# Moving small work between engines and stages in an eight-layer kernel: maxima on GpSimd, spreads before sums, and the scan's preparation beside another mixture

### Which function is being tuned?

```
x = x + mamba(norm(x))           # both directions: in_proj, conv, silu, delta, scan over 16 states, out_proj
x = x + moe0(norm(x))            # 16 experts in 4 groups, top 2, plus shared expert
x = x + attention1(norm(x))      # 16 heads of 64, relative bias
x = x + lora1(norm(x))           # 8 low-rank experts, top 2
x = x + attention2(norm(x))      # 16 heads of 8, rope, causal           (a2)
x = x + block2(norm(x))          # 16 heads of 8, rope; then 8 Gelu experts, top 2   (a3, second mixture)
x = x + memory(norm(x))          # F = ret*F + coef*v k^T ; y = (W_LTM + F) q
x = x + moe3(norm(x))            # 8 experts, silu(h1)*h3, top 2         (third mixture)

def mamba_dir(xi, z):            # the part ahead of the scan, then the scan
    xc = silu(conv(xi)); dt, B, C = xproj(xc)
    delta = softplus(dt @ dtproj + b)
    h = exp(delta*A)*h + delta*B*xc ; y = C.h + D*xc ; return y * silu(z)
```

### What was edited?

Six things change.

- `head8_parts`: the row maxima of a group are split into three bf16 parts by five small operations on GpSimd, no longer on VectorE. The turn of the query parts comes at the seventh step of the next group and not the third, without its four idle products, and the second pass lags by `PER + 8` steps and not `PER + 4`.
- `memory_parts`: the spreads of v and k of step g + 1 come ahead of the sum of step g - 1.
- `experts_parts` with two inputs (the third mixture): all of its first three products are put between the steps of the gate's arithmetic; 16 idle products go.
- `mamba_pre` in "last": its nominal times go from `t + 70` to `1.25 * t + 8`, which puts it beside the second mixture.
- Idle products on PE are held by waits and not by nominal times in rope, in the memory layer and ahead of its norm, and 18 new ones wait in the first mixture.
- `gates` also hands out the semaphore of its exponents.

```diff
         pieces.products, pieces.turn, pieces.exponents, pieces.move, pieces.weights = products, turn, exponents, move, weights
-        pieces.combed, pieces.moved, pieces.shifted = combed, moved, shifted
+        pieces.combed, pieces.moved, pieces.shifted, pieces.exped = combed, moved, shifted, exped
         return pieces
...
     def norm_parts(st, tag, src, dst, small, at, dst_t=None, banks=None, rms=False, sq=None, gain_t=None, gain=None,
-                   shift=None, after=None, spare=None, idle=0):
+                   shift=None, after=None, spare=None, idle=0, later=()):
...
                 idle_products(spare, idle)
+                for event in later:
+                    pe.wait_ge(*event)
+                    idle_products(spare, idle)
             yield at + 3.6
...
-    def mamba_pre(st, fetch, delay=0.0):
+    def mamba_pre(st, fetch, delay=0.0, stretch=1.0):
...
                 for t in program(engine):
-                    yield t + delay
+                    yield stretch * t + delay
...
                     last.then_inc(hid, 1)
-                    if i == 2:
-                        idle_products(DOWN[1], 16)
                     last = nc.tensor.matmul(place("gate", i), w_gate[:, i * P:(i + 1) * P], XT[:, :], start=True, stop=True)
...
-            for t in gate.weights(dve, beside=lambda i: None if i else multiply(0)):
-                yield at + 1.0 + t
+            for t in gate.weights(dve, beside=multiply):
+                yield at + 1.0 + 1.25 * t
             dve.wait_ge(gate.combed, 1)
             for i in range(n):
-                if i >= 1:
+                if i >= 3:
                     yield at + 0.2 + step * i + (2.6 if both else 1.8)
...
                         pe.wait_ge(cp, NJ)
-                        idle_products(PS[7], 20)
+                        idle_products(PS[7], 8)
+                        pe.wait_ge(cast, 2)
+                        idle_products(PS[7], 8)
+                        pe.wait_ge(cast, 4)
+                        idle_products(PS[7], 8)
                     if i == 1:
...
-            for g in range(NG):
-                yield G0 + STEP * g
-                t, o = g * GP // TF, g * GP % TF // GP
-                by_d, by_e = (WBF(n, 3 * TF)[:, o * P:(o + 1) * P] for n in ("rows_d", "rows_e"))
-                if g == 0:
-                    pe.wait_ge(ev, 6)
-                else:
+            def picks(g):
+                o = g * GP % TF // GP
+                return g * GP // TF, *(WBF(n, 3 * TF)[:, o * P:(o + 1) * P] for n in ("rows_d", "rows_e"))
+
+            def spread_vk(g):
+                t, by_d, by_e = picks(g)
+                if g:
                     pe.wait_ge(vd, g)
...
                 nc.tensor.matmul(KB, by_e, rows3[:, 1, t, :], start=True, stop=True).then_inc(reps, 1)
+
+            yield G0
+            pe.wait_ge(ev, 6)
+            spread_vk(0)
+            for g in range(NG):
                 yield G0 + STEP * g + 1.6
+                t, _, by_e = picks(g)
                 if g:
...
                 nc.tensor.matmul(QB, by_e, rows3[:, 0, t, :], start=True, stop=True).then_inc(q_up, 1)
+                if g + 1 < NG:
+                    spread_vk(g + 1)
                 if g:
...
         ln2 = norm_parts(st, "ln2", Y, XN, SMALL, 73.0, gain=W("g2"), shift=W("be2_2"))
-        ln3 = norm_parts(st, "ln3", XO, XN, SMALL, 79.0, dst_t=XT, banks=(PS[5], PS[4]), after=(freed, 1), spare=PS[4], idle=24)
+        ln3 = norm_parts(st, "ln3", XO, XN, SMALL, 79.0, dst_t=XT, banks=(PS[5], PS[4]), after=(freed, 1), spare=PS[4], idle=8, later=((ln2.normed, NJ), (freed, 1)))
         shared = ExitStack()
...
                 nc.tensor.matmul(banks[j][:, 0:3 * D], XT[:, j * P:(j + 1) * P], w_qkv, start=True, stop=True).then_inc(pj, 1)
-            for i in range(32):
-                yield at + 2.0 + 0.46 * i
-                idle_products(spare, 1)
+            yield at + 2.4
+            idle_products(spare, 8)
+            yield at + 5.0
+            pe.wait_ge(vcp, NJ)
+            idle_products(spare, 10)
+            for n in range(1, 5):
+                yield at + 8.9 + 2.2 * n
+                pe.wait_ge(split_off, n)
+                idle_products(spare, 8)
...
         PER = GH * NJ
-        LAG = PER + 4
+        LAG = PER + 8
         PR = 2 * GH
...
         kept = st.sem(f"{tag}_kept") if causal else None
+        pch = st.sem(f"{tag}_pchain")
         end = at + u * (N + LAG + 9)
...
                 order += [("S", s)] + [("turn", s)] * (4 <= s < H)
-            if s % PER == 2 and 1 <= s // PER <= NGR:
+            if s % PER == 6 and 1 <= s // PER <= NGR:
                 order.append(("Q", s // PER - 1))
...
                         turn(s)
-                if s % PER == 2 and 1 <= s // PER <= NGR:
+                if s % PER == 6 and 1 <= s // PER <= NGR:
                     g = s // PER - 1
-                    to = take("Q", g)
-                    idle_products(to, 4)
-                    to = to.bitcast(BF16)
                     pe.wait_ge(split, g + 1)
+                    to = take("Q", g).bitcast(BF16)
                     view = parts_q[:, :, :].rearrange("p (j r) s -> p j (r s)", j=NJ)
...
                     move(s)
-                if s % PER == 2 and 1 <= s // PER <= NGR:
+                if s % PER == 6 and 1 <= s // PER <= NGR:
                     g = s // PER - 1
...
         def gpsimd(pool):
-            for i in range(N if causal else 0):
-                yield base(i + LAG) + 1.0
-                lo = span("T", i)[0]
-                diagonal = prob[:, i % PR, lo:lo + P]
-                pool.wait_ge(exped, i + 1)
-                nc.gpsimd.affine_select(diagonal, diagonal, [[1, P]], ALU.is_ge, 0.0, base=0,
-                                        channel_multiplier=-1).then_inc(kept, 1)
+            link = Chain(pool, pch)
+            part = parts_q[:, :, :].rearrange("p (j h) s -> p j h s", j=NJ)
+            for s in range(N + LAG):
+                yield base(s) + 1.0
+                if s < N and s % PER == PER - 1:
+                    g = s // PER
+                    pool.wait_ge(maxed, s + 1)
+                    m = nmax[:, :, GH * g:GH * (g + 1)]
+                    for lvl in range(3):
+                        p = part[:, :, GH * g:GH * (g + 1), SK + lvl]
+                        ins = nc.gpsimd.tensor_copy(p, m)
+                        if lvl < 2:
+                            link(ins)
+                            link(nc.gpsimd.tensor_tensor(m, m, p, ALU.subtract))
+                    ins.then_inc(split, 1)
+                i = s - LAG
+                if causal and i >= 0:
+                    lo = span("T", i)[0]
+                    diagonal = prob[:, i % PR, lo:lo + P]
+                    pool.wait_ge(exped, i + 1)
+                    nc.gpsimd.affine_select(diagonal, diagonal, [[1, P]], ALU.is_ge, 0.0, base=0,
+                                            channel_multiplier=-1).then_inc(kept, 1)
...
             link = Chain(dve, ch)
-            part = parts_q[:, :, :].rearrange("p (j h) s -> p j h s", j=NJ)
             for s in range(N + LAG + 9):
...
                         V.tensor_reduce(nmax[:, j, h:h + 1], got, AX.X, ALU.max, negate=True).then_inc(maxed, 1)
-                    if s % PER == PER - 1:
-                        dve.wait_ge(maxed, s + 1)
-                        m = nmax[:, :, GH * g:GH * (g + 1)]
-                        for lvl in range(3):
-                            p = part[:, :, GH * g:GH * (g + 1), SK + lvl]
-                            ins = V.tensor_copy(p, m)
-                            if lvl < 2:
-                                link(ins)
-                                link(V.tensor_tensor(m, m, p, ALU.subtract))
-                        ins.then_inc(split, 1)
                 i = s - LAG - 8
...
                     project_down(NP0)
+                    pe.wait_ge(gate.exped, 1)
+                    idle_products(PS[4], 10)
+                    pe.wait_ge(gate.combed, 1)
+                    idle_products(PS[4], 8)
                     pe.wait_ge(parted, 1)
...
         with Stage("last", last=True, at_end=store) as st:
-            streams = [mamba_pre(st, lambda: one(xs, b + 2), delay=70.0)] if pre_next else []
+            streams = [mamba_pre(st, lambda: one(xs, b + 2), delay=8.0, stretch=1.25)] if pre_next else []
             streams.append(last_layers(st, scan_next))
```

### Where does the old version spend its time?

How to read it: one execution, slowest core, us unless ns; L and a number is a source line. 1 busy time by engine, 2 the same in 40 slices (tenths; PEclk the granted TensorE clock), 3 DMA queues, 4 the chain that set the end, 5 groups by cost and what they waited for, 6 DMA issues and landing times. The chain is left out here.

```text
span 5806.4 us, 69920 instructions
## 1 busy us (share of the span) xinstructions
PE 4747.6 (82%) x22098; PEld 2261.1 (39%) x22260; DVE 3747.8 (65%) x8628; ACT 2688.5 (46%) x5056; POOL 1427.7 (25%) x1580
## 2 busy tenths in 40 slices
PE   4688887987879788797877977789787987889888
PEld 2243243432434324343244432444233543444344
DVE  5666856678466784557855687555866568556554
ACT  2255543644436454364542645435453455436442
POOL 2612510135100450105401063010630116201100
PEclk8889998999989999899988999899998999989888
DMA  4311310122101221012200132001320113201000
GB/s 135 127 39 62 98 59 4 49 65 96 48 4 52 75 95 37 3 52 91 84 32 16 40 107 78 21 22 47 104 78 11 34 48 103 73 3 51 1 26 6
DMA packets 150419, 315.70 MB, mean 54 GB/s; under 512 B 16192, under 2 KB 24896, under 8 KB 150000
## 3 DMA queue, kind: packets, MB, share of 16 engines
q1 hardware_dynamic: 150016, 310.82, 16.6%
HBM read 307.55 MB, written 3.21 MB: 54 GB/s over the span
## 5 line engine op out<-in xcount | busy, mean ns | idle before, releaser
L754 POOL TENSOR_TENSOR heads_work<-heads_work,heads_c_all 128x512 f32<-128x512 f32 x384 | 493.7, 1288 | 584.0 <-DVE heads_work L788 582.5
L195 PE MATMUL BANKS<-WB 128*128 128x512 bf16 x1838 | 489.4, 404 | 147.1 <-issue 37.0
L1479 ACT ACTIVATE heads_prob<-BANKS 128x512 f32<-128x512 f32 (+3 forms) x768 | 379.2, 518 | 239.0 <-PE BANKS L1374 235.1
L721 PE MATMUL BANKS<-heads_work,WF 128*128 128x512 f32 x768 | 439.5, 655 | 13.6 <-POOL heads_work L754 8.9
L211 POOL TENSOR_TENSOR rstd<-rstd,WF 128x4 f32<-128x4 f32 x24 | 24.2, 1007 | 1693.2 <-DVE rstd L229 1693.2
L195 PEld LDWEIGHTS BANKS<-WB 128*128 128x128 bf16 x2000 | 196.4, 103 | 398.7 <-issue 221.6
L1374 PE MATMUL BANKS<-heads_parts_kT,heads_parts_qT 64*128 64x512 bf16 (+3 forms) x768 | 233.2, 352 | 81.5 <-DVE heads_nmax L1506 47.3
L2119 DVE CUSTOM_DVE_ANT_0 attn_biased<-BANKS,attn_toep 128x512 f32<-128x512 f32 x384 | 262.6, 684 | 35.6 <-DMA attn_toep<-bias_line 21.0
L2098 ACT COPY attn_probt<-BANKS 128x512 f32<-128x512 f32 x384 | 223.8, 583 | 126.2 <-PE BANKS L2024 123.8
L2090 ACT ACTIVATE attn_prob<-attn_biased,attn_nmax 128x512 f32<-128x512 f32 x384 | 280.3, 730 | 1.1 <-DVE attn_nmax L2119 1.0
L1503 DVE CUSTOM_DVE_ANT_0 BANKS<-BANKS,WF 128x384 f32<-128x384 f32 (+3 forms) x512 | 242.2, 503 | 51.7 <-PE BANKS L1374 50.1
(11 more groups left out here) (919 smaller groups left out, 10887.3 us busy)
## 6 DMA issues: line engine op xcount, KB each, us to landing
heads_c_all<-bc_rows SPq DMA_DIRECT2D x384, 256.0 KB, 3.2
heads_b_all<-bc_rows SPq DMA_DIRECT2D x192, 256.0 KB, 3.6
attn_toep<-bias_line SPq DMA_DIRECT2D x96, 448.0 KB, 4.4
last_x_w<-in_w SPq DMA_DIRECT2D x48, 512.0 KB, 4.2
s_c_all<-bc_rows SPq DMA_DIRECT2D x64, 256.0 KB, 3.4
yheads_c_all<-bc_rows SPq DMA_DIRECT2D x64, 256.0 KB, 3.2
s_b_all<-bc_rows SPq DMA_DIRECT2D x32, 256.0 KB, 3.7
yheads_b_all<-bc_rows SPq DMA_DIRECT2D x32, 256.0 KB, 3.5
```

What stands on the lines that cost most here:

```text
L195: nc.tensor.matmul(bank, ident_b, bc(ident_b[:, 0:1], [P, SEQ]), start=True, stop=True)
L721: nc.tensor.matmul(SUM, ident, work[:, m % RW, :], start=(n == 0), stop=(n == NS - 1)).then_inc(acc, 1)
L754: nc.gpsimd.tensor_tensor(work[:, m % RW, :], work[:, m % RW, :], c_all[:, m % RC, :], ALU.mult).then_inc(rd, 1)
L1479: nc.scalar.activation(prob[:, i % PR, lo:hi], bank("T", i)[:, lo:hi], ACT.Exp).then_inc(exped, 1)
```

### What were the times without the change?

| what | us |
|---|---|
| median of three runs | 5811.65 |
| the profiled execution, its own time | 5808.34 |
| its span | 5806.4 |
| PE / VectorE / ScalarE / GpSimd busy over the span | 4747.6 / 3747.8 / 2688.5 / 1427.7 |
| a stretch of "heads", 4100 to 4120: PE, VectorE, ScalarE, GpSimd busy of 20 | 17.82, 17.85, 12.76, 14.95 |
| a stretch of the second mixture, 4340 to 4360: PE, VectorE, ScalarE busy of 20 | 20.00, 2.98, 7.56 |
| a stretch of the memory layer, 4420 to 4440: PE, VectorE, ScalarE busy of 20; granted clock | 16.22, 19.09, 13.53; 0.69 |

### What was expected?

Two stages were taken to matter, "last" and "heads", with VectorE fullest in "heads" and TensorE full in the second mixture. 5812 - 50 - 40 - 24 = 5698, put at 5710 us for worse burst collisions; range 5590 to 5800.

### Faster or slower?

Change in run time: -2.8%.

The kernel after takes 5653.25 us (median of four runs, 5647.6 to 5662.38) against 5813.14 us before: ratio 0.972, 95% interval 0.9691 to 0.9748, 160 us less. The profiled execution took 5647.6 us, its span is 5645.7 us.

The account below looks back on a forecast made before the run.

Parts of the forecast that it names:

- The memory layer gives back 38 us a batch when the part leaves: In "last": moving the part ahead of the scan away frees about 38 us per loop batch, an upper estimate.
- The second mixture loses 30 us: Second mixture, full on TensorE: taking in the part costs 30 us a batch, leaving 8 us gain, 50 us in six.
- said: 16: Second mixture: the part's 16 fp32 products of 512 columns take about 16 us on TensorE.
- The attentions gain 5 us a batch, 40 in all: "heads": relief of VectorE and the later turn, less added costs, gain 5 us a batch, 40 us in eight.
- 8.8 us of VectorE operations a batch: "heads": five small operations per group, about 0.22 us apart, leave VectorE, the fullest engine: 8.8 us a batch.
- costs that it did not size: "heads": two fills longer by four steps and PE's new ordered waits in rope, set against the gain without a size.
- Rope's new waits as a small cost: Rope in "heads": PE's new ordered waits stand against the gain; no size of their own given.
- GpSimd has room for the maxima: "heads": GpSimd waits 94.6 us for the scan and has room.
- Spreading v and k a step earlier in the memory layer, 1 us a batch: Memory layer: the spreads save about 1 us a batch, within 24 us in eight together with the third mixture.
- The third mixture, 2 us a batch: Third mixture: products beside its gate and 16 idle products fewer save about 2 us a batch.
- the sum of its terms, 5698 us: Whole kernel: 5812 less 50 (move), 40 ("heads") and 24 (third mixture and memory spreads) gives 5698 us.
- The other 12 us: Whole kernel: forecast set at 5710 us instead of the summed 5698, as the bursts may collide worse.

### Why was the prediction right, and where its terms were off?

The direction and the range (5590 to 5800 us) were right, the time of 5710 us was 57 us too high. The 160 us have two main causes. First, the part ahead of the scan left the memory layer for the second mixture: put back alone into the finished kernel it cost 59 us (5712.45 against 5653.25), moved alone in the kernel before it gained 50 us (5765.5 against 5815.9). Second, the attentions with heads of 8 got their new form, with the row maxima split on GpSimd, a later turn of the query parts without idle products, and a longer lag: with all of it as before, the finished kernel took 5742.44 us, 89 us more. Some 35 to 50 of these 89 us are, by an estimate, the price of rope's idle products, now held by waits, beside the old form: on the kernel before they cost 35 us, and in the finished kernel with the old form both attentions took 284.4 us per loop batch, 7.3 us more than before the change. With just the five small operations back on VectorE, and the later turn kept, the kernel took 5792.23 us, a ratio to before of 0.9954 and not 0.972, 136 us more. By stages the traces give 81 us to the second mixture and memory layer, 42 us to the attentions beside the scan, 20 us to the third mixture and 11 us to the first.

- **The memory layer gives back 38 us a batch when the part leaves: right.** The seventh batch, which never had the part, was the measure. With the move alone the stretch got 39.2 us shorter. VectorE was the fullest engine there, and in the whole change its busy time fell from 72.14 of 97.61 us to 39.58 of 56.54.
- **The second mixture loses 30 us: right.** It lost 28.4 us, and 30.3 with the move alone. The terms held as well, in one batch's trace: 15.3 us of products on the full PE (said: 16), and 11.0 us in which PE waited for Gelus that stood behind nine added table loads and a burst of Abs, Relu, Exp and Ln. So the move alone pays only the difference, about 9 us in each of six batches.
- **The attentions gain 5 us a batch, 40 in all: the total was right by luck, the step from counted operations to time was wrong.** The prediction took 8.8 us of VectorE operations a batch and subtracted costs that it did not size. Measured were 41.6 us, but 4.0 in a loop batch and 14.2 in the last batch, where no scan runs beside. In the loop, where the clock stayed full, the five operations and the shorter waits gave 5.2 us of 63.9 in the third batch's first attention of heads of 8, and the longer lag took 3.2 back. What was not in the sum at all is how the edits lean on each other through the clock. With the operations on VectorE, and with neither the idle products ahead of the turn nor anything in their place, PE stood still twice for about 1.1 us, and the granted clock was then 0.50 for about 24 us. In that kernel the stretch from first to last maximum took 72.3 us, against 58.7. The fall is seen behind the gaps, its cause is argued.
- **Rope's new waits as a small cost: mis-sized.** The idle products held by these waits (50, where 32 had stood at nominal times), alone on the kernel before, made it slower, ratio 1.006, 35 us. Beside the new form of the attentions they cost nothing: with the 32 at nominal times the finished kernel took 5661.39 us, 8 us more, and 6.5 of these lie in the attentions of the last batch (196.1 against 189.6 us).
- **GpSimd has room for the maxima: right.** It does them in 6.1 us of casts and 3.7 us of subtractions a batch, and waited 77.9 us for the scan in the sixth loop batch's "heads". The Trainium skill ("Perfetto Trace Analysis", Optimizing Scalar/DVE Operations) warns that the two engines share an SBUF read port, so that offloading between them "might not help". Here it did help: with the five operations on VectorE, beside the later turn, the kernel took 136 us more.
- **Spreading v and k a step earlier in the memory layer, 1 us a batch: too small.** The norm and memory layer got 2.6 and 2.7 us shorter in the last two batches, which never had the part beside them; with the part put back beside it, it was 3.4 us. The spreads and the idle products held by waits count together here, and no run took them apart.
- **The third mixture, 2 us a batch: 2.5 measured. The first mixture was left out:** with its 18 idle products it took 1.4 us less a batch. They stand where PE had waited, and in the sixth batch the clock behind them is 1.00 where it had been 0.72. No run took these two edits alone. But the first mixture took 41.6 to 42.0 us in all five kernels with its edit and 43.2 to 43.4 in the three without, the third 59.2 to 59.8 and 62.1 to 63.3.

Against the sum of its terms, 5698 us, the 46 us that were missing are 23 in the second mixture and memory layer, 11 in the first mixture, 4 in the third, 2 in the attentions and the rest elsewhere. The other 12 us had been added in case the bursts collided worse, which they didn't.

### What carries over to other kernels?

Where one stage fills VectorE and the stage ahead of it fills PE, moving independent work over frees what a batch without that work shows, and costs its products on PE plus what its ScalarE bursts hold up: read both before moving, and count the table loads. A small operation on the fullest engine should be priced by who waits behind it and not by its own duration, since four groups of 1.1 us on VectorE took a stretch from 58.7 to 72.3 us, with a fall of the clock in it. Idle products that hold the clock should be tried together with the code that runs behind them: here the same ones cost 35 us beside one form of the attentions and nothing beside another.

### What did the runs show of the hardware?

- With the five small operations on VectorE, the granted clock fell from 1.00 to 0.50, the lower of the two levels (1.2 GHz), after PE had been busy 1.09 and 0.82 of two stretches of 2 us. It stayed there for about 24 us, although PE was busy for most of that time, up to 2.00 of 2 us. In the finished kernel it stayed at 1.00 with 1.03 and 1.32 of 2 us at the same place, and also with 0.84 and 1.20 of 2 us some 20 us later, so these rows alone don't tell when it falls.
- It also fell, to 0.52 over 8 us, some 40 us behind a rope kept busy with idle products, after 8 us in which PE had been busy 6.30 at 1.00. At the low clock PE was busy 8.00 of 8. What made it fall there isn't settled.
- The same instructions of the finished kernel took 142.4 us or 147.2 us in the second attention with heads of 8, depending on the batch: with one fall of the clock among its steps (0.77 and 0.59 in two stretches of 8 us) or with two (0.66 and 0.50, then 0.65 and 0.71).
- A table load took 1.28 us, with 1.31 us from the end of the activation ahead to the start of the next, and Exp followed by Ln took a load each.
